# Rolling the unrolled main loops of a fused attention and expert kernel on Trainium2

## The chip, the cores and the metric

The kernel runs on one core of one Trainium2 chip. The metric is the device time of one execution in microseconds. TensorE, VectorE (DVE), ScalarE (ACT), GpSimd (POOL) and SyncE (SP) each run an instruction stream of their own and meet only in semaphores.

## What is computed

One transformer block on x of shape (4, 1024, 256), float32, with 16 heads of 16 channels, relative positions within 4 tokens, and 8 experts of which each token uses 2:

```python
x = L0_attn_hidden_states
xn = _layernorm(x, axis=-1)
x = x + attention(xn) + experts(xn)

# attention
attn_weights = einsum('btd,bsd->bts', q, k) + _rel_to_abs(einsum('btd,md->btm', q, rel_k))
attn_probs = softmax(attn_weights)
attn_output = einsum('bts,bsd->btd', attn_probs, v) + einsum('btm,md->btd', rel_weights, rel_v)

# experts
top_w, top_idx = top_k(softmax(x @ gate_w + gate_b), 2)      # weights divided by their sum
h = silu(einsum('td,edf->tef', x, w1)) * einsum('td,edf->tef', x, w3)
out = einsum('ted,te->td', einsum('tef,efd->ted', h, w2), combine)
```

## The kernel before

Three stages follow one another, each a block in which every engine has a function with its whole program.

`norm_and_project` handles the 4096 tokens in 8 chunks of 512. Per chunk: layer norm on VectorE (`normed`), transposes, the products with Wq, Wk, Wv, transposes back and small products for the relative scores on TensorE, copies on ScalarE, and 14 or so transfers from SyncE that put the rows and the two float16 parts of q and k to DRAM. ScalarE also streams each expert's w1 and w3 through to sum their magnitudes. `chunks` calls the body of each engine with the chunk number n, its parity and n // 2. Each chunk prepares the norm of the next.

`attention` works on 16 groups of 4 heads. Per group TensorE runs a first pass (`pass1`, L714, 32 tiles of 128x1024 as two halves) whose row maxima VectorE takes (L855, in `maxima`), and a second pass (`pass2`, L724 and the masking matmuls of L728, 64 steps) whose results ScalarE turns into exponentials (L910, in `exps`), which TensorE multiplies with the values (L741). The first pass of group g+1 is woven into the second pass of group g. The maxima of a group go through VectorE (L863 to L868), a transpose on TensorE (L759), a copy on ScalarE (L899), and two transfers of SyncE (L577) into rows of `qs`; TensorE waits for these at the head of the group (`pe.wait_ge(m_in, ...)`, the sequencer wait of L775). GpSimd meanwhile forms the window products of the relative scores (L639) and scatters token rows to the experts' slots.

`finish_and_experts` runs 39 slots of 256 token rows, each with one expert's weights; the first 32 slots carry one tile of 128 tokens of the attention's finish each (`stages`), and the parts of a tile are spread over its slot and the next. In a slot, f runs over 8 pieces of the hidden width: TensorE's products `pa` (L1311), ScalarE's Silu (L1436, e_sg), VectorE's product (L1529, e_hT), TensorE's `outputs` two pieces later (L1320). Beside them ScalarE and VectorE split the next slot's weights into two float16 parts (L1397 e_wh, L1507 e_wl) and its columns (L1389 e_xh, L1499 e_xl). ScalarE copies a tile's row of exponentials (L1411, e_e), for which GpSimd waits to form e_xb and e_prod (L1260, L1262). SyncE loads weights ahead; the expert's number comes from a table with `value_load` (L1204). Then `combine` adds the experts' sums.

In the program before, all loops are Python loops: every wait carries a constant and every address but the expert's is a constant. A wait of one engine instruction rides on that instruction; a second wait in a row becomes an instruction of its own on the engine's sequencer (L56, in `after`, or the line of the wait). `nc.disable_value_cache = True` is set, so a value computed from a register is computed again wherever it is used. The bodies are written so that they also take a slot, chunk or group number that is a register (`isinstance(n, int)`).

Of the kernel before, what the change touches and what calls it, by code (L numbers as in the profile page):

```python
# [13 lines left out]
NB, L, E = 4, 1024, 256  # L14
# [6 lines left out]
NC = T // CH  # L21
# [4 lines left out]
NG = NB * H // HG  # L26
# [17 lines left out]
NS = 2 * T // TS + X - 1  # L44
# [8 lines left out]
def after(eng, sem, value):  # L53

    if not (isinstance(value, int) and value <= 0):
        eng.wait_ge(sem, value)  # L56
# [19 lines left out]
def norm_and_project(nc, c, dr, x, Wq, bq, Wk, bk, Wv, bv, rel_k, gate_w, gate_b, band, dst, meta, spare, table, iota_e, slot_expert, size, w1, w3, wsum):  # L76

    with ExitStack() as ctx:
# [62 lines left out]

        def chunks(eng, body):

            for n in range(NC):
                body(n, n % 2, n // 2)

        with nc.Block() as block:
            @block.sync
# [79 lines left out]
            def _(dve):  # L228
# [99 lines left out]
                dve.wait_ge(w_in, 16 * N_LOAD)  # L328
                dve.wait_ge(const_ok, 3)
                chunks(dve, chunk)  # L330

            @block.scalar
# [132 lines left out]
def attention(nc, c, dr, band, bmax, neg, oa, dst, meta, spare):  # L465
# [12 lines left out]
    with ExitStack() as ctx:  # L478
# [49 lines left out]
        def turn(u, n):  # L528

            return (u * XS + n) % B2  # L530
# [28 lines left out]
        with nc.Block() as block:  # L559
            @block.sync  # L560
            def _(sp):
# [30 lines left out]
                def step(g, b2, g2, u, more1=True, more2=True):  # L592

                    maximum(g + 1, 1 - u)
                    if more1:
                        sp.wait_ge(s1_ok, X1 * (g + 2))
                        load1(g + 3, 1 - u)
                    if more2:
                        sp.wait_ge(pv_ok, 2 * TB * (g + 1))
                        load2(g + 2, b2, g2, u)  # L600
# [7 lines left out]
                step(1, 0, 3, 1)  # L608
                for z in range(N_ZERO // 2, N_ZERO):
                    sp.dma_start(zeros[z], zero[:].broadcast_to([P, 6, XE])).then_inc(zero_out, 16)  # L610
                for r in range(NB - 2):
                    for v in range(4):
                        step(4 * r + 2 + v, r + 1, v, v % 2)
                sums = dr["moe"].rearrange("(n p) e -> p n e", p=P)
# [90 lines left out]
            def _(pe):  # L705
# [98 lines left out]
                    pass1(0, 0, n)  # L804
                maximum_rows(0, False)
                group(0, 0, 1, carried=False)
                for g in range(1, NG - 2):
                    group(g, g % 2, g // 2 + 1)
                group(NG - 2, 0, NG // 2, groups_behind=1)
                group(NG - 1, 1, NG // 2, groups_behind=0)  # L810
                values(NG - 1, 1, 2 * TB - 1, 0)
# [71 lines left out]
            def _(act):  # L883
# [18 lines left out]
                def exps(b, v, before=None):  # L902

                    g, u = NG // NB * b + v, v % 2
                    for n in range(XS):
                        k = n // HG
                        act.wait_ge(s2_ok, g * XS + n + 1)
                        if n % HG == 0:
                            after(act, pv_ok, g * 2 * TB + k - BP + 1)
                        nc.scalar.activation(pr[:, k % BP, n % HG], s2[:, turn(u, n)], ACT.Exp,  # L910
                                             scale=SPREAD ** -2).then_inc(exp_ok, 1)
                        if n == 3 and before:
                            copy_sums(g - 1, 1)
                        if n == 8 and before:
                            keep_rows(*before, 1)
                        if n == TB * HG + 3:
                            copy_sums(g, 0)
                        if n == TB * HG + 8:
                            keep_rows(b, v, 0)
                        if n == XS - MLEAD - 1 and not (isinstance(b, int) and g == NG - 1):  # L920
                            keep_maximum(g + 1)
                final = NG // NB - 1
                keep_maximum(0)
                exps(0, 0)
                for v in range(1, final + 1):
                    exps(0, v, (0, v - 1))
                for b in range(1, NB):
                    for v in range(final + 1):
                        exps(b, v, (b, v - 1) if v else (b - 1, final))
                copy_sums(NG - 1, 1)  # L930
                keep_rows(NB - 1, final, 1)

# [151 lines left out]
def finish_and_experts(nc, c, dr, x, Wo, bo, rel_v, band, oa, w1, w3, w2, table, iota_e, slot_expert, wsum):  # L1084
# [5 lines left out]
    with ExitStack() as ctx:  # L1090
# [57 lines left out]
        TSLOTS = NT  # L1148
# [36 lines left out]
        def slots(eng, body):  # L1185


            for s in range(NS):
                body(s, s % 2, s // 2, tiles=s <= TSLOTS)

        def stages(s, u, f, tiles, table):

# [517 lines left out]
```

## Time and profile before

| what | value |
|---|---|
| time, median of 3 runs | 1871.14 us (1868.5 to 1898.64) |
| the profiled execution's own time | 1868.5 us |
| its span in the profile | 1866.8 us |
| granted TensorE clock, mean | 0.945 |
| instructions in the profile | 35,202 |
| TensorE busy | 89% |
| VectorE busy | 78% |
| ScalarE busy | 59% |
| GpSimd busy | 41% |

The page gives an engine's busy time and its share of the span, then groups of instructions by line: the busy time of the group, the mean of one in ns, and the idle time of the engine just before them with what ended it. Waits, branches and register instructions of a sequencer don't count as busy. "PEld" is TensorE's weight load, which overlaps its matmuls.

### The profile page before, as it was taken

What the parts mean: (1) busy time and instruction counts of PE and PEld (TensorE: products, weight loads), DVE (VectorE), ACT (ScalarE), POOL (GpSimd) and SP (SyncE); (2) the same over time, 40 slices, a digit from 0 to 9 for tenths busy, and PEclk for the clock granted to TensorE, in tenths of its full rate; (3) what the DMA queues carried; (4) which work ended last, traced back from release to release, by engine and by line L of the source; (5) the groups of instructions that cost most, each with busy time, mean ns of one, the idle gap of its engine ahead of it and who ended that gap; (6) DMA issues with size and microseconds to landing.
All of it is one profiled execution on the core that took longest, in us unless ns stands there. A gap on an engine that the chain in (4) does not pass through costs nothing. (4 is left out here: it accounts for less than half of the span.)

```text
span 1866.8 us, 35202 instructions
## 1 busy us (share of the span) xinstructions
PE 1660.3 (89%) x13691; PEld 1014.3 (54%) x13691; DVE 1462.1 (78%) x2633; ACT 1097.4 (59%) x2121; POOL 758.6 (41%) x535
## 2 busy tenths in 40 slices
PE   5995248999999999999994999999999999999991
PEld 3774002333333333333332788788887888878880
DVE  3556488888888899988822999989999899997652
ACT  3674005888888888888885554455544555445540
POOL 2000654555555555566100454445444454442120
PEclk9997557999999999999997999999999999999995
DMA  5997744784445545755204677777777777766745
GB/s 164 380 386 268 197 172 99 206 223 103 103 109 113 119 118 113 188 162 155 53 2 173 226 250 246 226 237 230 254 242 217 240 242 246 238 200 192 205 130 185
DMA packets 200806, 355.25 MB, mean 190 GB/s; under 512 B 17008, under 2 KB 147200, under 8 KB 192448
## 3 DMA queue, kind: packets, MB, share of 16 engines
q1 hardware_dynamic: 166240, 238.30, 43.1%
q0 software_dynamic: 25824, 93.73, 17.3%
q10 hardware_dynamic: 8576, 20.97, 2.9%
q8 instruction: 108, 1.77, 0.4%
q14 instruction: 58, 0.48, 0.1%
HBM read 281.47 MB, written 71.22 MB: 189 GB/s over the span
## 5 line engine op out<-in xcount | busy, mean ns | idle before, releaser
L855 DVE CUSTOM_DVE_ANT_0 t_seen<-t_s,hide 128x1024 bf16<-128x1024 f32 x512 | 610.9, 1221 | 82.3 <-PE t_s L714 81.6
L910 ACT ACTIVATE t_pr<-t_s 128x512 f32<-128x512 f32 x1024 | 559.1, 602 | 123.6 <-PE t_s L728 83.7
L714 PE MATMUL t_s<-t_ks,t_qs 48*128 48x512 f16 x1024 | 366.5, 406 | 79.1 <-DVE t_mx L855 55.6
L1436 ACT ACTIVATE e_sg<-e_pa,e_down 128x256 f32<-128x256 f32 x312 | 147.7, 473 | 397.1 <-PE e_pa L1311 392.3
L724 PE MATMUL t_s<-t_qs,t_ks 50*128 50x512 f16 x1024 | 350.0, 388 | 6.8 <-DMA t_qs<-t_mt 5.0
L1507 DVE SCALAR_TENSOR_TENSOR e_wl<-e_ws,e_up,e_wh 128x512 f16<-128x512 f32 x312 | 319.6, 1036 | 13.3
L741 PE MATMUL t_po<-t_pr,t_vx 128*32 128x256 f32 x4096 | 329.5, 394 | 0.1
L1320 PE MATMUL e_py<-e_w2s,e_hT 128*128 128x256 f32 x1248 | 322.9, 382 | 0.7 <-DVE e_hT L1529 0.7
L639 POOL TENSOR_TENSOR t_kw<-t_kw,t_qw 128x2304 f32<-128x2304 f32 x32 | 162.2, 5069 | 248.4 <-issue 180.9
L1311 PE MATMUL e_pa<-e_xh,e_wh 128*128 128x256 f16 x1248 | 239.8, 274 | 25.4 <-DVE e_xl L1499 18.5
L1248 POOL DMA_INDIRECT expert_sums<-e_y,e_token x78 | 140.5, 1801 | 291.7 <-DMA expert_sums<-e_y,e_token 204.8
L1311 PE MATMUL e_pa<-e_xl,e_wh 128*128 128x256 f16 x1248 | 239.1, 273 | 0.0
L1311 PE MATMUL e_pa<-e_xh,e_wl 128*128 128x256 f16 x1248 | 238.9, 273 | 0.0
L1320 PEld LDWEIGHTS e_py<-e_w2s,e_hT 128*128 128x128 f32 x1248 | 213.0, 191 | 22.7 <-DVE e_hT L1529 0.9
L724 PEld LDWEIGHTS t_s<-t_qs,t_ks 50*128 50x128 f16 x1024 | 88.3, 94 | 242.5 <-ACT t_pr L910 139.2
L1529 DVE SCALAR_TENSOR_TENSOR e_hT<-e_pa,e_down,e_sg 128x256 f32<-128x256 f32 x312 | 146.2, 468 | 94.1 <-ACT e_sg L1436 94.1
L1397 ACT ACTIVATE e_wh<-e_ws,e_up 128x512 f16<-128x512 f32 x312 | 217.4, 711 | 0.0
L1311 PEld LDWEIGHTS e_pa<-e_xh,e_wh 128*128 128x128 f16 x1248 | 116.9, 98 | 83.0 <-DVE e_xl L1499 31.2
L714 PEld LDWEIGHTS t_s<-t_ks,t_qs 48*128 48x128 f16 x1024 | 82.6, 94 | 144.5 <-DVE t_mx L855 118.9
L728 PEld LDWEIGHTS t_s<-far,eye 64*128 64x128 bf16 x1152 | 106.2, 97 | 64.4 <-issue 4.0
L728 PE MATMUL t_s<-far,eye 64*128 64x72 bf16 (+2 forms) x1152 | 138.4, 191 | 0.0
L1475 DVE TENSOR_REDUCE e_o<-e_prod 128x128 f32<-128x1152 f32 x64 | 136.5, 2133 | 0.0
(229 smaller groups left out, 1901.1 us busy)
## 6 DMA issues: line engine op xcount, KB each, us to landing
e_ws<-in_L_ffn_w_dram SPq DMA_DIRECT2D x78, 1024.0 KB, 5.3
e_w2s<-in_L_ffn_w_dram SPq DMA_DIRECT2D x39, 1024.0 KB, 6.4
e_vs<-v_rows POOLq DMA_DIRECT2D x32, 1152.0 KB, 6.0
t_kw<-k_rows POOLq DMA_DIRECT2D x22, 1152.0 KB, 9.7
a_wone<-in_L_ffn_w_dram ACTq DMA_DIRECT2D x16, 1024.0 KB, 8.9
t_qs<-q_parts SPq DMA_DIRECT2D x96, 128.0 KB, 4.1
t_ks<-k_parts SPq DMA_DIRECT2D x96, 128.0 KB, 8.0
t_kw<-k_rows SPq DMA_DIRECT2D x10, 1152.0 KB, 6.5
```

The source lines that it names most:

```text
L639: nc.gpsimd.tensor_tensor(held, held, qw[:, u:u + 1, :].broadcast_to([P, NM, E]), ALU.mult).then_inc(mul_ok, 1)
L714: last = nc.tensor.matmul(s1[:, buf, half * CH:(half + 1) * CH], qs[lows, u, h, i * P:(i + 1) * P], ks[lows, u, h, half * CH:(half + 1) * ...
L724: last = nc.tensor.matmul(s2[:, bank, :], ks[highs, u, h, i * P:(i + 1) * P], qs[highs, u, h, half * CH:(half + 1) * CH], start=True, stop ...
L728: last = nc.tensor.matmul(s2[:, bank, a:a + m], c["eye"][SIDE:P, r, :], c["far"][SIDE:P, r, j:j + m], start=False, stop=(x == len(far) - 1 ...
L741: last = nc.tensor.matmul(po[h * VW:(h + 1) * VW, cols], vx[:, u, i, h * VW:(h + 1) * VW], pr[:, k % BP, h, cols], start=(i == 0 and part ...
L855: nc.vector.tensor_tensor_reduce(out=seen[:, buf, :], in0=s1[:, buf, :], in1=c["hide"][:, (TB - 1 - i) * P:(TB - 1 - i) * P + L], scale=1. ...
L910: nc.scalar.activation(pr[:, k % BP, n % HG], s2[:, turn(u, n)], ACT.Exp, scale=SPREAD ** -2).then_inc(exp_ok, 1)
L1311: last = nc.tensor.matmul(pa[:, f % PA, j, :], w[:, u, j, k, f * P:(f + 1) * P], x[:, u, k, :], start=(i == 0), stop=(i == len(parts) - 1))
L1320: last = nc.tensor.matmul(py[:, i, 0:E], hT[:, f, i * P:(i + 1) * P], w2s[:, u, f, :], start=(f == 0), stop=(f == FC - 1))
L1397: nc.scalar.activation(wh[:, u, m, k, cols], ws[:, m, k, cols], ACT.Copy, scale=up[:, m, bass.ds(s, 1)]).then_inc(wh_ok, 1)
L1436: nc.scalar.activation(sg[:, f % 2, :], pa[:, f % PA, 0, :], ACT.Silu, scale=down[:, 0, bass.ds(s, 1)]).then_inc(g_ok, 1)
L1507: nc.vector.scalar_tensor_tensor(out=wl[:, u, m, k, cols], in0=ws[:, m, k, cols], scalar=up[:, m, bass.ds(s, 1)], in1=wh[:, u, m, k, cols] ...
```

## The change

Four unrolled loops are turned into counted loops of the hardware (`Fori(start, end)`, whose body is in the program once). Each body covers an even number of turns, so that double buffers keep fixed names, and the first and last turns stay outside where they differ. In `chunks` that is chunks 2 to 5, in two rounds of two, on SyncE, TensorE, VectorE and ScalarE. In attention it is steps 2 to 9 on SyncE (two rounds of four), groups 1 to 12 on TensorE (six rounds of two), groups 4 to 11 on ScalarE (two rounds of four). VectorE's and GpSimd's attention loops stay unrolled. In `slots` it is slots 3 to 28 (13 rounds of two) and 33 to 36 (two rounds of two), on SyncE, TensorE, VectorE and ScalarE; GpSimd's loop over slots stays unrolled. In the rolled turns the number g, n or s is a register expression, and so are the waits' values and the addresses made from it.

```diff
         def chunks(eng, body):
 
-            for n in range(NC):
-                body(n, n % 2, n // 2)
+            body(0, 0, 0)
+            body(1, 1, 0)
+            with eng.Fori(1, NC // 2 - 1) as b:
+                body(2 * b, 0, b)
+                body(2 * b + 1, 1, b)
+            body(NC - 2, 0, NC // 2 - 1)
+            body(NC - 1, 1, NC // 2 - 1)
...
-                for r in range(NB - 2):
+                with sp.Fori(0, NB - 2) as r:
                     for v in range(4):
                         step(4 * r + 2 + v, r + 1, v, v % 2)
...
-                for g in range(1, NG - 2):
-                    group(g, g % 2, g // 2 + 1)
+                with pe.Fori(0, NG // 2 - 2) as r:
+                    group(2 * r + 1, 1, r + 1)
+                    group(2 * r + 2, 0, r + 2)
+                group(NG - 3, 1, NG // 2 - 1)
...
-                for b in range(1, NB):
-                    for v in range(final + 1):
-                        exps(b, v, (b, v - 1) if v else (b - 1, final))
+                with act.Fori(1, NB - 1) as b:
+                    exps(b, 0, (b - 1, final))
+                    for v in range(1, final + 1):
+                        exps(b, v, (b, v - 1))
+                for v in range(final + 1):
+                    exps(NB - 1, v, (NB - 1, v - 1) if v else (NB - 2, final))
...
-            for s in range(NS):
-                body(s, s % 2, s // 2, tiles=s <= TSLOTS)
+            for s in (0, 1, 2):
+                body(s, s % 2, s // 2)
+            with eng.Fori(1, TSLOTS // 2 - 2) as r:
+                body(2 * r + 1, 1, r)
+                body(2 * r + 2, 0, r + 1)
+            for s in range(TSLOTS - 3, TSLOTS + 1):
+                body(s, s % 2, s // 2)
+            with eng.Fori(TSLOTS // 2, (NS - 3) // 2) as r:
+                body(2 * r + 1, 1, r, tiles=False)
+                body(2 * r + 2, 0, r + 1, tiles=False)
+            for s in (NS - 2, NS - 1):
+                body(s, s % 2, s // 2, tiles=False)
```

## Rows read from the trace of the kernel before

**Rows 1.** The page's first part: busy us, share of the span, instructions.
```profile
PE 1660.3 (89%) x13691; PEld 1014.3 (54%) x13691; DVE 1462.1 (78%) x2633; ACT 1097.4 (59%) x2121; POOL 758.6 (41%) x535
```

**Rows 2.** Busy time in stretches: length, PE, PEld, DVE, ACT, POOL, clock, DMA share, GB/s.
```profile
340.00:780.00 440.00, 430.79 (x4658) 157.62 (x4658) 395.33 (x701) 363.98 (x692) 234.60 (x159) 1.00 0.58 142
...
61.99:78.86 16.87, 16.78 (x90) 12.26 (x90) 9.20 (x36) 10.70 (x18) 0.00 (x0) 1.00 1.06 397
...
1217.88:1238.96 21.08, 20.54 (x146) 16.98 (x145) 19.14 (x31) 10.64 (x24) 10.02 (x7) 1.00 0.75 237
...
1702.30:1720.20 17.90, 17.90 (x133) 15.30 (x132) 11.22 (x22) 9.63 (x19) 3.53 (x2) 1.00 0.65 189
```

**Rows 3.** Groups by line, 330 to 900 us: busy us, mean ns, idle before.
```profile
L855 DVE CUSTOM_DVE_ANT_0 t_seen<-t_s,hide 128x1024 bf16<-128x1024 f32 x416 | 496.2, 1222 | 57.1 <-PE t_s L714 56.5
```

**Rows 4.** Timeline near a group's head, SyncE and TensorE: start us, us, what.
```profile
775.44 1.15 SPq L577 DMA_DIRECT2D t_qs<-t_mt  x2
...
778.20 0.64 PE L741 MATMUL t_po<-t_pr,t_vx 128*32 128x256 f32 x8
778.77 0.39 PE L724 MATMUL t_s<-t_qs,t_ks 50*128 50x512 f16 x1
```

**Rows 5.** By tile t_qs and by line L775 near 779.7 us.
```profile
DMA to landing us min/median/max: 3.1/3.6/4.4
...
L775 PEldq EVENT_SEMAPHORE  x1: 51/51/51, 779.7 to 779.7; - x1
```

**Rows 6.** By line L1204 and L1208, SyncE's register work: ns min/median/max, first and last.
```profile
L1204 SPq TENSOR_LOAD <-table x117: 262/270/516, 998.6 to 1793.4; - x117
L1204 SPq FUSED_REGOPS  x117: 152/152/186, 999.1 to 1793.7; - x117
L1204 SPq SEQ_ASSERT  x117: 18/18/37, 999.4 to 1793.9; - x117
...
L1208 SPq FUSED_REGOPS  x39: 42/42/47, 1002.4 to 1794.0; - x39
L1208 SPq MOVE e_w2s<-in_L_ffn_w_dram x39: 29/29/37, 1002.5 to 1794.1; - x39
```

**Rows 7.** Timeline of SyncE, 1217 to 1220 us.
```profile
1217.88 0.37 SPq L1207 DMA_DIRECT2D e_xr<-slot_rows  x1
1219.00 0.38 SPq L1208 DMA_DIRECT2D e_w2s<-in_L_ffn_w_dram  x1
```

**Rows 8.** By line L56, waits that are an instruction of their own.
```profile
L56 ACTq EVENT_SEMAPHORE  x635: 17/17/38, 49.1 to 1823.1; - x159
L56 PEldq EVENT_SEMAPHORE  x266: 51/51/885, 34.4 to 1811.8; - x133
L56 DVEq EVENT_SEMAPHORE  x94: 21/21/50, 33.2 to 1810.6; - x94
```

**Rows 9.** Waits of TensorE: us in total, times, longest.
```profile
PE e_pa L1311 <- DVE e_xl L1499: 18.5, 32, 1.7
```

**Rows 10.** Timeline of VectorE, ScalarE and GpSimd in two expert slots.
```profile
1218.14 3.57 DVE L1507 SCALAR_TENSOR_TENSOR e_wl<-e_ws,e_up,e_wh 128x512 f16<-128x512 f32 x1
...
1236.21 0.48 DVE L1529 SCALAR_TENSOR_TENSOR e_hT<-e_pa,e_down,e_sg 128x256 f32<-128x256 f32 x1 [0.35 <-ACT e_sg L1436]
1236.82 0.75 DVE L1507 SCALAR_TENSOR_TENSOR e_wl<-e_ws,e_up,e_wh 128x512 f16<-128x512 f32 x1
...
1235.70 0.47 ACT L1436 ACTIVATE e_sg<-e_pa,e_down 128x256 f32<-128x256 f32 x1 [2.42 <-PE e_pa L1311]
...
1217.05 4.11 POOL L1262 TENSOR_TENSOR e_prod<-e_vs,e_e 128x2304 f32<-128x2304 f32 x1
```

**Rows 11.** The page's DMA queues: packets, MB, share of 16 engines.
```profile
q8 instruction: 108, 1.77, 0.4%
q14 instruction: 58, 0.48, 0.1%
```

**Rows 12.** Waits from 40 to 165 us.
```profile
PEld a_pv L443 <- DVE a_vx L266: 3.5, 8, 1.2
```

## Prediction, made before the result was known

> **What bounds the kernel now.** Read the page's busy shares first, then the windows by stage, then in each stage who waits for whom. TensorE is busy 1660.3 us with 13,691 matmuls [rows 1], and in every long stretch it is the fullest engine: 430.79 of 440 us in the middle of attention, 16.78 of 16.87 us in one chunk of the projection, 20.54 of 21.08 us in one expert slot that carries an attention tile, 17.90 of 17.90 us in one without [rows 2]. So the end moves when TensorE's stream is held up, or when something TensorE waits for comes later.
>
> In attention a group takes 44.0 us (ten groups in 440 us: the 4658 matmuls and as many weight loads are 466 of each per group [rows 2]). VectorE's maxima are close behind: 32 per group at 1222 ns are 39.1 us, and it still idles 57 us over the stretch, for TensorE [rows 3]. At the head of a group there is hardly any slack. SyncE issues the two transfers of the maxima row from 775.44 to 776.59 us [rows 4]; such transfers land 3.6 us after issue in the median, and TensorE's sequencer passes its wait at L775 at 779.7 us [rows 5], that is, as the landing comes and not earlier. So the sequencer enters each group with nothing issued ahead.
>
> In an expert slot with a tile TensorE idles 0.54 us [rows 2], for e_xl before the first matmul of the next slot; this wait recurs 32 times for 18.5 us [rows 9]. Behind it is a closed chain: the slot starts, ScalarE's first Silu and its copy of e follow, GpSimd forms e_prod (1217.05 us, 4.11 us long), VectorE's split that meets it takes 3.57 us (from 1218.14 us) where another takes 0.75, and VectorE then works without a gap until its next idle, 0.35 us at 1236.21 us [rows 10]; e_xl is near the end of that run. Whatever is added on this chain is added to the slot. In each of the eight chunks of the projection a weight load of TensorE waits for VectorE's a_vx, 3.5 us in all [rows 12]: again no slack.
>
> **The change part by part.** No arithmetic, transfer, buffer or order changes. Four kinds of thing are added where a loop is rolled: (1) waits whose value is now worked out from the loop's counter, (2) addresses worked out from it, (3) the branch back, (4) the fetch of instructions behind that branch. What goes away is instruction text alone: the two instruction queues moved 1.77 and 0.48 MB in 108 and 58 packets, 0.4% and 0.1% of the DMA engines [rows 11]. That is worth nothing on an engine that doesn't wait for them, so I take 0 for the gain; the other bound is given as a rival.
>
> What one computed value costs. The trace of before has such work on SyncE only. Between the end of one issue (1217.88 + 0.37) and the next (1219.00) lie 0.75 us [rows 7], in which stand a load of 270 ns, register instructions of 152 and 42, an assertion of 18 and a move of 29 [rows 6]: 511 ns of work, and 0.24 us in six gaps, 40 ns each. The 42 ns instruction is the one like ours (a product by a constant), so one value costs 42 + 40 = 82 ns on SyncE. A bare sequencer wait takes 17 ns on ScalarE, 21 on VectorE and 51 on TensorE [rows 8]; scaled so, one value costs 82 ns on ScalarE, about 95 on VectorE and between 82 and 3 x 42 + 40 = 166 ns on TensorE. All of it is the sequencer's work. It costs nothing while the engine has something issued ahead. It costs its full length where two waits stand in a row, or a wait and then a computed address: the first wait holds the sequencer, and the register work of the next comes after the release.
>
> Projection, chunks 2 to 5 (one back branch on each engine). TensorE is full, and DMA is too (share 1.06) [rows 2]. The one place with no slack is a_vx to its matmul: VectorE's two waits and TensorE's one, 0.2 to 0.3 us. The 12 small band additions each get computed addresses, but they fall where VectorE has idle time. 4 x 0.3 us plus one fetch, taken at 2 us and mostly covered: 3 us. Bounds 0 and 10.
>
> Attention, groups 1 to 12 on TensorE (six rounds of two), 4 to 11 on ScalarE, 2 to 9 on SyncE; VectorE and GpSimd keep their text. Per group TensorE gets 123 computed waits (64 for s2 buffers, 32 for s1 buffers, the rest at values, outputs, maxima and head), 10 to 20 us of sequencer time beside 932 instructions in 44.0 us. Whether that fits depends on what one plain instruction costs the sequencer. The rows bound it from above: four and four value matmuls with their loads, 16 instructions, go by in 0.57 us (778.20 to 778.77) [rows 4], 36 ns each, and that is the array's pace, so the sequencer needs at most that. 932 x 36 ns = 33.5 us, with 10 to 20 us more 43.6 to 53.9 us against 44.0. From below it may be far less; I take it that it fits, and keep the excess as a rival. What remains is latency at the head: one computed value after the release of L775 on TensorE (0.08 to 0.17 us), one each on TensorE's maximum transpose and ScalarE's copy ahead of the transfer (0.1 us each), and on ScalarE one value between release and start of every fourth exponential. That is 0.3 to 0.5 us at the head and as much again over the exponentials: 0.8 us x 12 = 10 us. Five back branches on TensorE fall just before the L775 wait, which hides most of a fetch: 0.4 us each, 2 us. Together 12 us, bounds 0 and 12 x 9.9 = 119.
>
> Experts, slots 3 to 28 (13 rounds) and 33 to 36 (2 rounds), on SyncE, TensorE, ScalarE and VectorE. On the closed chain: TensorE's slot head has three waits in a row (e_xl, e_wl, the pa buffer), so two values follow the release of e_xl, 0.16 to 0.33 us; ScalarE's Silu has two waits and a computed scale, two values, 0.16 us; VectorE's run has some 36 values at 95 ns, 3.4 us in a run of over 12, hidden. 0.45 us x 26 = 12 us; bounds 0 and 1 us a slot. In slots 33 to 36 TensorE waits for nothing [rows 2]: 0.
>
> The back branch. 1.77 MB in 108 packets against 27,382 matmuls and loads is one packet per 254 instructions, and each part of the text came once. A body of two groups is 1,864 instructions plus 246 register instructions, over eight packets, so its start is long gone when the branch goes back and has to be fetched anew; the other engines' packets are half as large. The Trainium skill (Runtime: NRT & Kernel Launch, Instruction fetch mechanics) says that a taken branch to text outside the two resident blocks stalls until it is fetched, and that full unrolling is preferred for this; before has no branch back, so its trace doesn't show it. What the fetch costs no row shows. A packet itself takes 0.4% x 16 x 1866.8 / 108 = 1.1 us on TensorE's queue and 0.5 us on the other [rows 11]; a transfer from issue to landing takes 3.1 to 4.4 us [rows 5]. I take 2 us between them. TensorE, with a slot's last matmuls issued ahead, hides that. ScalarE idles 2.42 us there [rows 10]. VectorE doesn't: its last addition of a tile is held by its own chain, so it comes to the branch within 1 us of the 0.35 us idle at 1236.21 and starts hT some 1 to 1.3 us late [rows 10]. The split behind it then falls under GpSimd's 4.11 us instead of ahead of it, and the run before e_xl gets one hT and one split longer: 0.4 + 0.65 = 1.05 us. 12 back branches x 1.05 = 13 us; bounds 0 (text still there, or covered) and 12 x 3.3 us = 40.
>
> Sum: 3 + 12 + 12 + 13 = 40 us. The profiled execution took 1868.5 us (span 1866.8), 2.6 under the median of 1871.1 of the runs shown; 1868.5 + 40 = 1908.5, and against the median scale 1911.
>
> **The rivals.** Hidden: sequencers are far enough ahead, text stays resident, and the computed waits cost only branches: +0 to +12 us, 1875. For it: TensorE never waits for hT, ScalarE idles much in experts. Against it: the two places with no slack.
>
> TensorE's sequencer becomes the bound in attention: if one plain instruction costs 30 ns and one value 166, a group is 28 + 20.4 = 48.4 us, 4.4 more, 53 us for 12; with the rest 1965. It decides from the point where both together pass 44.0 us. Against it: bursts of 36 ns are no sign that issue is at its limit.
>
> A long fetch: at 4.4 us, like a landing under load, VectorE loses 3.3 us at each of 12 branches, and TensorE 1 to 1.5 us at each of 5 in attention: 40 + 7 in place of 15, 1943. For it: DMA is 0.75 busy in the slots [rows 2].
>
> Faster: the split that takes 3.57 us comes out of GpSimd's way, because VectorE is later or earlier than e_prod. TensorE can then gain only its 0.54 us wait, in 26 slots: 14 us, and with the instruction traffic gone from a full DMA at most 1855. It decides if the split's start moves by over 1 us ahead of e_prod; but all that the change adds makes VectorE later.
>
> **How the numbers follow.** Forecast 0.40 (1890 to 1930), hidden 0.24, sequencer-bound 0.14, long fetch 0.17, faster 0.05. The likeliest is 1911 us. Two in ten left out, at the top and below the hidden case, give 1870 to 1965. A measurement of this kernel tells about 2% (37 us) from no change. Slower by over 2% (above 1908.5) are a little over half of the forecast case, all of two rivals: 0.54. Within 2%: 0.43. Faster by over 2% needs 37 us, which not even the last rival gives: 0.03.
>
> **What would show it.** In attention the group period: 44.0 now, 44.8 to 45 by the forecast, over 48 if the sequencer is the bound, with TensorE idle for nothing the profile names. In experts the pairs of slots: one of two at 21.5 us, the next at 22.5, with VectorE's hT late behind each back branch; an equal 21.1 would prove the fetch hidden. Instruction packets: still about 108 if text is fetched each round, a third of that if it stays. Slots 33 to 36 should stay at 17.9 us. I am wrong if the chunks of the projection lose over 2 us each, if a register instruction on TensorE or VectorE is much over 166 ns, or if slots with a tile do not lengthen.

## The result and the profile after

The change made the kernel slower: 1968.3 us median (1957.0 to 2005.4) against 1884.6 for the kernel before, timed beside it on the same chip (1868.5 to 1898.6), and slower by a ratio of 1.051 with a 95% interval of 1.035 to 1.067. The ratio is taken from the fast executions alone (1957.0, 1957.6 and 1978.9 us against 1868.5 and 1871.1), without the slower ones of 2005.4 and twice 1898 us. The median is 3 us above the predicted range of 1870 to 1965 us, with two of the four executions inside it, and the loss is more than twice the 40 us that were forecast. The profiled execution of after took 1957.95 us, 89.4 us more in its span than the one of before (1956.2 against 1866.8).

The page of after, first part, two instruction queues, and three groups of instructions (busy us, mean ns, idle before them and for whom):

```profile
PE 1686.3 (86%) x13691; PEld 1021.1 (52%) x13691; DVE 1472.0 (75%) x2633; ACT 1097.5 (56%) x2121; POOL 750.3 (38%) x535
...
q8 instruction: 92, 1.51, 0.3%
q14 instruction: 51, 0.42, 0.1%
...
L862 DVE CUSTOM_DVE_ANT_0 t_seen<-t_s,hide 128x1024 bf16<-128x1024 f32 x512 | 610.7, 1221 | 146.3 <-PE t_s L719 145.4
...
L729 PE MATMUL t_s<-t_qs,t_ks 50*128 50x512 f16 x1024 | 363.2, 401 | 47.2 <-issue 35.8
...
L1331 PE MATMUL e_pa<-e_xh,e_wh 128*128 128x256 f16 x1248 | 239.6, 274 | 50.2 <-DVE e_xl L1519 43.1
```

Against [rows 1] TensorE is 26 us busier with the same 13,691 matmuls (22 of the 26 us in attention), and the span grew by far more than that. Two idle times stand out: 35.8 us at L729 (pass 2 of attention) put down to "issue", that is, to nothing the profile shows as a releaser; and 43.1 us in the slots for e_xl, which was 18.5 us before [rows 9]. Single durations are unchanged (t_seen 1221 ns, against 1222 in [rows 3]).

To place the 89.4 us, cut the span at two instructions that each stage has once per group or slot: ScalarE's copy t_mt of the maxima, at the head of each of 16 attention groups, and VectorE's e_xl, once in each of 39 slots. By tile, of after (xcount: ns min/median/max, first and last start):

```profile
L906 ACT COPY t_mt<-t_s x16: 258/258/260, 274.7 to 1010.8; 64x128 f16<-64x128 f16 x16
...
L1519 DVE SCALAR_TENSOR_TENSOR e_xl<-e_px,e_xh x39: 671/672/691, 1077.9 to 1896.1; 128x512 f16<-128x512 f32 x39
```

The same of before:

```profile
L899 ACT COPY t_mt<-t_s x16: 258/258/258, 276.7 to 948.9; 64x128 f16<-64x128 f16 x16
...
L1499 DVE SCALAR_TENSOR_TENSOR e_xl<-e_px,e_xh x39: 671/680/691, 1016.4 to 1805.3; 128x512 f16<-128x512 f32 x39
```

| stretch | before, us | after, us | difference | predicted |
|---|---|---|---|---|
| start to first t_mt (projection and first maxima) | 276.7 | 274.7 | -2.0 | +3 |
| first to last t_mt (attention) | 672.2 | 736.1 | +63.9 | +12 |
| last t_mt to first e_xl (its end, routing) | 67.5 | 67.1 | -0.4 | 0 |
| first to last e_xl (expert slots) | 788.9 | 818.2 | +29.3 | +25 |
| last e_xl to the end | 61.5 | 60.1 | -1.4 | 0 |

The slots' total is near the forecast, and by another way than forecast, as will be seen. Attention is five times over it. All of its loss lies in six of the fifteen intervals between maxima. The windows of two neighbouring intervals of after (length, PE, PEld, DVE, ACT, POOL, clock, DMA share), then the first cut at the idle time, then two slots:

```profile
420.99:474.54 53.55, 44.73 (x466) 16.41 (x466) 39.50 (x71) 36.48 (x69) 23.54 (x17) 0.90 0.40 90
474.54:518.70 44.16, 43.14 (x466) 15.90 (x466) 39.53 (x71) 36.33 (x70) 23.72 (x17) 1.00 0.47 109
...
420.99:427.18 6.19, 6.13 (x72) 2.40 (x71) 4.73 (x9) 5.02 (x10) 5.57 (x8) 1.00 0.56 99
427.18:434.78 7.60, 0.00 (x1) 0.01 (x1) 0.73 (x2) 0.07 (x1) 7.44 (x3) 0.63 0.76 200
434.78:439.20 4.42, 4.42 (x33) 1.58 (x34) 2.11 (x3) 2.28 (x4) 3.08 (x6) 0.50 0.29 90
...
1568.66:1590.76 22.10, 20.67 (x144) 16.98 (x144) 19.40 (x31) 10.64 (x23) 10.13 (x6) 1.00 0.72 226
1590.76:1612.96 22.20, 20.67 (x144) 16.98 (x144) 19.49 (x32) 10.63 (x23) 9.73 (x6) 1.00 0.71 225
```

A group costs 44.16 us where nothing happens, 0.2 more than before. The one ahead of it costs 53.55: TensorE stands still for 7.60 us and then works for 4.4 us at half the granted clock, its lower level (1.2 of 2.4 GHz), which is the other 2 us. The six long intervals take 53.6, 58.1, 56.5, 54.3, 53.8 and 51.3 us, 63.6 us together over 44.0 each: the whole loss of attention. In the slots the first interval that holds rolled turns is 22.6 us and all others are 22.1 or 22.2 us by turns, where [rows 2] have 21.08: the two slots of a round are 0.1 us apart, in place of 1.

What TensorE was doing at 427 us is on its sequencer. By line L812, the Fori over pairs of groups on TensorE; then L934, the one on ScalarE; then L1200, the slots (ns min/median/max, first and last start):

```profile
L812 PEldq COMPARE_BRANCH  x6: 83/8394/8772, 425.7 to 929.3; - x6
...
L934 ACTq COMPARE_BRANCH  x2: 40/45/50, 683.2 to 886.6; - x2
...
L1200 PEldq COMPARE_BRANCH  x13: 76/213/247, 1188.9 to 1720.5; - x13
L1200 ACTq COMPARE_BRANCH  x13: 40/45/50, 1191.3 to 1722.7; - x13
L1200 DVEq COMPARE_BRANCH  x13: 50/56/78, 1194.2 to 1725.7; - x13
```

The branch at the end of TensorE's body starts at 425.7 us and takes 8.5 us; the others that go back take 8.7, 8.3, 8.8 and 6.3 us, and the sixth, which falls through, 83 ns. Each sits in one of the long intervals. Each comes 4.7 us after the copy t_mt of its group. In before the sequencer came to its wait at L775 4.54 us after that copy in 13 of the 16 groups, so it reaches this place at nearly the same moment with the branch as it did without. ScalarE's copy in before and in after, and SyncE's transfers of the copied row in after (line L582):

```profile
775.16 0.26 ACT L899 COPY t_mt<-t_s 64x128 f16<-64x128 f16 x1 [0.88 <-PE t_s L759]
...
420.99 0.26 ACT L906 COPY t_mt<-t_s 64x128 f16<-64x128 f16 x1 [0.88 <-PE t_s L764]
...
L582 SPq DMA_DIRECT2D t_qs<-t_mt x32: 508/578/646, 275.0 to 1011.7; - x32
DMA to landing us min/median/max: 1.8/1.8/2.5
```

TensorE's timeline at the first branch back (start us, us):

```profile
426.54 0.64 PE L746 MATMUL t_po<-t_pr,t_vx 128*32 128x256 f32 x8
434.78 0.60 PE L729 MATMUL t_s<-t_qs,t_ks 50*128 50x512 f16 x1 [7.60 <-issue]
```

The eight value matmuls are all that the sequencer had issued ahead. The sixth long interval has no branch of TensorE. It holds ScalarE's only branch back, at 683.2 us; there the branch itself takes 50 ns and the wait stands behind it (ScalarE's timeline):

```profile
683.08 0.60 ACT L917 ACTIVATE t_pr<-t_s 128x512 f32<-128x512 f32 x1 [0.38 <-PE t_s L733]
690.79 1.08 ACT L917 ACTIVATE t_pr<-t_s 128x512 f32<-128x512 f32 x2 [7.11 <-issue]
```

In the slots TensorE's branch back takes 0.21 us. From 1190 to 1720 us the trace has no packet on TensorE's instruction queue (q8), where each of the five rounds after a branch back in attention has ten: the two-slot body stays where it is. A short branch alone would not show this for ScalarE, whose wait in attention stood behind the branch. But the other instruction queue (q14) has three packets in those 530 us, for 13 rounds on three engines, so ScalarE, VectorE and SyncE do not fetch their bodies anew either. Those bodies are 132, 168 and 56 instructions; ScalarE's in attention is 631.

### The profile page after: what moved, and what is told of

Its sections match the earlier page's. It is cut to its first block and busy times, and to the rows that moved or that the text cites. A ratio compares the mean times of both kernels' runs of the same rounds, so it can differ in the third digit from the quotient of the medians.

```text
span 1956.2 us, 41290 instructions
## 1 busy us (share of the span) xinstructions
PE 1686.3 (86%) x13691; PEld 1021.1 (52%) x13691; DVE 1472.0 (75%) x2633; ACT 1097.5 (56%) x2121; POOL 750.3 (38%) x535
## 5 line engine op out<-in xcount | busy, mean ns | idle before, releaser
L862 DVE CUSTOM_DVE_ANT_0 t_seen<-t_s,hide 128x1024 bf16<-128x1024 f32 x512 | 610.7, 1221 | 146.3 <-PE t_s L719 145.4
L719 PE MATMUL t_s<-t_ks,t_qs 48*128 48x512 f16 x1024 | 377.4, 419 | 78.4 <-DVE t_mx L862 53.4
L729 PE MATMUL t_s<-t_qs,t_ks 50*128 50x512 f16 x1024 | 363.2, 401 | 47.2 <-issue 35.8
L746 PE MATMUL t_po<-t_pr,t_vx 128*32 128x256 f32 x4096 | 337.9, 403 | 0.1
L1331 PE MATMUL e_pa<-e_xh,e_wh 128*128 128x256 f16 x1248 | 239.6, 274 | 50.2 <-DVE e_xl L1519 43.1
L729 PEld LDWEIGHTS t_s<-t_qs,t_ks 50*128 50x128 f16 x1024 | 89.8, 95 | 290.4 <-ACT t_pr L917 158.4
L1268 POOL DMA_INDIRECT expert_sums<-e_y,e_token x78 | 129.5, 1661 | 276.6 <-DMA expert_sums<-e_y,e_token 185.7
L733 PEld LDWEIGHTS t_s<-far,eye 64*128 64x128 bf16 x1152 | 110.7, 100 | 72.8 <-issue 19.1
L733 PE MATMUL t_s<-far,eye 64*128 64x72 bf16 (+2 forms) x1152 | 143.8, 197 | 0.0
```

The costliest lines, as they stand in the source:

```text
L719: last = nc.tensor.matmul(s1[:, buf, half * CH:(half + 1) * CH], qs[lows, u, h, i * P:(i + 1) * P], ks[lows, u, h, half * CH:(half + 1) * ...
L729: last = nc.tensor.matmul(s2[:, bank, :], ks[highs, u, h, i * P:(i + 1) * P], qs[highs, u, h, half * CH:(half + 1) * CH], start=True, stop ...
L733: last = nc.tensor.matmul(s2[:, bank, a:a + m], c["eye"][SIDE:P, r, :], c["far"][SIDE:P, r, j:j + m], start=False, stop=(x == len(far) - 1 ...
L746: last = nc.tensor.matmul(po[h * VW:(h + 1) * VW, cols], vx[:, u, i, h * VW:(h + 1) * VW], pr[:, k % BP, h, cols], start=(i == 0 and part ...
L862: nc.vector.tensor_tensor_reduce(out=seen[:, buf, :], in0=s1[:, buf, :], in1=c["hide"][:, (TB - 1 - i) * P:(TB - 1 - i) * P + L], scale=1. ...
L1331: last = nc.tensor.matmul(pa[:, f % PA, j, :], w[:, u, j, k, f * P:(f + 1) * P], x[:, u, k, :], start=(i == 0), stop=(i == len(parts) - 1))
```

## The experiments

My theory after the result: two costs. (A) In attention a body is too long to stay in the engine's instruction memory; its start is fetched again at each branch back, behind other transfers, and the engine stands still. (B) In the slots no fetch happens; the 1.07 us per slot is register work on the closed chain of TensorE, ScalarE and VectorE. Rivals: register work is what slows attention; the fetch happens in the slots too; one engine alone makes the slots longer.

**Loops written out again, each stage by itself.** attn_unrolled is the change with both attention loops of TensorE and ScalarE written out, slots_unrolled the change with the slots written out:

```diff
-                with pe.Fori(0, NG // 2 - 2) as r:
-                    group(2 * r + 1, 1, r + 1)
-                    group(2 * r + 2, 0, r + 2)
-                group(NG - 3, 1, NG // 2 - 1)
+                for g in range(1, NG - 2):
+                    group(g, g % 2, g // 2 + 1)
...
-                with act.Fori(1, NB - 1) as b:
+                for b in range(1, NB):
...
```

```diff
-            with eng.Fori(1, TSLOTS // 2 - 2) as r:
-                body(2 * r + 1, 1, r)
-                body(2 * r + 2, 0, r + 1)
...
+            for s in range(NS):
+                body(s, s % 2, s // 2, tiles=s <= TSLOTS)
```

> The change with TensorE's and ScalarE's attention loops unrolled again (SyncE's stays rolled). Theory F and rival R agree here that attention is back at 44.0 us per group, 1957 - 64 = 1893 us; it tells whether anything of the 64 us belongs to SyncE's loop or to the projection: then it stays above 1900 us.

> The change with the loops over expert slots unrolled on all engines; projection and attention stay rolled. Both theories: slots back at 21.1 us, 1957 - 29 = 1928 us. If the slots also lost time to something outside their own loops (later prefetch of weights), less than 29 us come back.

attn_unrolled: 1920.7 us, ratio to before 1.020 (1.011 to 1.029). slots_unrolled: 1954.5 us, ratio 1.026 (1.014 to 1.038). By these intervals it is unclear for both whether they are more than 2% slower than before. The windows of the middle of attention in attn_unrolled:

```profile
340.00:780.00 440.00, 430.78 (x4656) 157.28 (x4653) 395.07 (x700) 363.98 (x691) 235.62 (x160) 1.00 0.58 143
```

That is [rows 2] to within 0.01 us of TensorE's busy time; from first to last t_mt it takes 671.3 us, and the slots keep their 22.1 us. In slots_unrolled it is the other way round: slots of 21.08 and 17.90 us again, attention 735.5 us as in the change:

```profile
L906 ACT COPY t_mt<-t_s x16: 259/259/260, 274.7 to 1010.2; 64x128 f16<-64x128 f16 x16
...
L1509 DVE SCALAR_TENSOR_TENSOR e_xl<-e_px,e_xh x39: 671/675/692, 1103.0 to 1892.0; 128x512 f16<-128x512 f32 x39
```

The two losses are separate and each belongs to its loops. The spans don't add up as neatly (1908.8 and 1952.7), because the stretch between the stages took 78.9 and 92.8 us instead of 67. There the granted clock fell, as it did in slots_pe4, which has no loop in attention (last section).

**A hint ahead of the branch back.** hinted is the change with the language's hint at the head of the body that its end will branch back, on both attention loops; late_hint has TensorE's hint alone, in the middle of the body, with the counter and the branch of the loop written out by hand for it.

```diff
+def hinted(nc, eng, start, end):
+    return nc.Fori(start, end, engines=OrderedEngineSet([eng.engine]), hint_back_edge=True)
...
-                with pe.Fori(0, NG // 2 - 2) as r:
+                with hinted(nc, pe, 0, NG // 2 - 2) as r:
...
-                with act.Fori(1, NB - 1) as b:
+                with hinted(nc, act, 1, NB - 1) as b:
```

> All five loops rolled as in the change, but the attention loops of TensorE and ScalarE carry a prefetch hint for their branch back, at the top of each round; all else equal. Theory F (the 63.6 us that attention gained are waits for instruction text at those two branches): TensorE's branches back fall from 8.5 us to under 1 us, the group periods that were 51 to 58 us fall to about 44.2, and the whole to about 1957 - 60 = 1897 us. Rival R (the register work itself holds the sequencer back at the head of a round): nothing changes, 1957 us.

> The change, with the prefetch hint of TensorE's attention branch placed between the two groups of a round, some 1,070 instructions ahead of the branch in place of 2,150; ScalarE's loop carries none. If the first hint failed because the fetched text was displaced again before the branch, the branches fall from 8.5 to under 1 us and the time by 40 us or more, to 1915 us. If TensorE's hint does nothing wherever it stands, branches stay at 8.5 us and the time at 1957.

hinted: 1963.6 us, ratio to before 1.042 (1.031 to 1.054). By line, its two loops, and the window of the interval that had ScalarE's stall:

```profile
L817 PEldq BRANCH_PREFETCH_HINT  x6: 36/36/50, 349.1 to 848.7; - x6
L817 PEldq COMPARE_BRANCH  x6: 87/8510/8954, 437.3 to 937.4; - x6
L939 ACTq BRANCH_PREFETCH_HINT  x2: 31/43/55, 497.3 to 701.7; - x2
L939 ACTq COMPARE_BRANCH  x2: 44/54/64, 701.2 to 894.8; - x2
```

```profile
695.41:739.64 44.23, 43.11 (x466) 15.89 (x465) 39.43 (x71) 36.35 (x70) 23.63 (x17) 1.00 0.48 109
```

On ScalarE the hint takes the whole stall away (54.24 us becomes 44.23). That did not shorten attention as a whole in this profile: it takes 735.6 us from first to last t_mt (283.4 to 1019.0), since two earlier intervals came out longer, 61.1 us for the first and 59.1 at a granted clock of 0.80 for the fourth, where the change has 58.3 and 53.55. On TensorE it changes nothing at the head of the body (8.5 us) nor in its middle: late_hint's branches take 8.5, 8.6, 8.8, 8.5 and 5.9 us, and ScalarE's interval, without a hint, 54.7 again. The single execution of late_hint took 1972.6 us (before on that chip: 1891.6); its second interval, which has no branch back, was 55.9 us at a granted clock of 0.82. The theory had 1897 us for hinted and branches under 1 us on both engines, and missed for TensorE. Why TensorE doesn't act on it stays open.

**Each attention loop alone.** pe_attn_unrolled is the change with TensorE's attention loop alone written out (the first edit above without ScalarE's); pe_unrolled_act_hint is that with the hint on ScalarE's loop.

> The change with TensorE's attention loop alone written out; ScalarE's, SyncE's and all loops of the experts stay. My theory: each stall in attention belongs to the branch back of one engine with a body that is not in its instruction memory any more. Then the five long groups of TensorE fall to 44.0 to 44.2 us, and one group stays long, the one with ScalarE's only branch back: 54 us (+10). Attention from first to last maximum 672 + 10 to 12 = 683 us, the slots of the experts as in the change (22.1 us), the span near 1867 + 11 + 29 = 1907, or up to 25 us more where TensorE's clock falls to its lower level at the end of attention, as it did in three profiles so far. The rival (the loops' instruction fetches hold up the data transfers, and with them the groups): the other groups stay above 45 us although TensorE fetches as straight code does.

> The same, and ScalarE's loop over pairs of groups gets the hint at its branch back that took its stall away once. Theory: attention then costs what it does in the kernel before, 672 to 675 us with groups of 44.0 to 44.2, though ScalarE's and SyncE's loops are still there with all their register work. The span near 1867 + 2 + 29 = 1898 us, plus up to 25 us where the clock falls at the end of attention. The rival: the hint's gain in the run with the hint was chance, and group 7 is 54 us again: 1908 us.

pe_attn_unrolled took 1906.1 us and pe_unrolled_act_hint 1897.8, beside 1879.3 for before on the same chip. Two intervals of the first, then the middle of attention of the second:

```profile
598.13:642.20 44.07, 43.09 (x466) 15.62 (x465) 39.42 (x71) 36.37 (x69) 23.64 (x17) 1.00 0.48 109
642.20:696.70 54.50, 48.05 (x466) 17.01 (x465) 39.62 (x71) 36.53 (x69) 23.55 (x17) 0.84 0.37 89
```

```profile
340.00:780.00 440.00, 430.42 (x4650) 156.52 (x4650) 394.15 (x701) 363.36 (x690) 235.44 (x159) 1.00 0.58 142
```

As theory A says (683 us of attention expected for the first, 682.6 measured): TensorE's five long intervals are gone, ScalarE's one stays, and with the hint that goes too. Attention from first to last t_mt is then 672.3 us, before's 672.2, with ScalarE's and SyncE's loops and all their computed waits still in it. So the register work there costs 0.1 us a group (44.07 with it, 43.97 with TensorE's and ScalarE's loops written out); TensorE's own is worth another 0.1 (44.16 with it, 44.07 without). SyncE's loop goes back at 591.5 us in the change, in an interval of 44.17 us, and so costs nothing.

**What the fetch waits for.** TensorE's first instruction packet after the branch starts 5.8 to 6.2 us after it in four of the five cases and 3.1 us in the fifth, which has the shortest branch (6.3 us). Beside the four, GpSimd has just issued its window load of 1152 KB. small_windows is the change with that load cut to 128 KB for all but the first tiles; it leaves out the other rows of the window, so that the relative scores of those tiles are computed from stale rows:

```diff
+            eng.dma_start(kw[:, u, 0:E], k_v[t]).then_inc(came[u], 16)
...
-                        load_window(pool, t + 2, t % 2, win_in)
+                        small_window(pool, t + 2, t % 2, win_in)
```

> The change, with GpSimd's window loads of attention's later tiles cut from nine rows per token to one (1152 KB to 128 KB; the relative scores of those tiles come out of stale rows, so that part of the computation is changed). Theory Q (the fetch behind TensorE's branch back stands behind transfers already queued): the branches of 8.3 to 8.8 us fall to about 6.3 us, what the one branch took that had no window load beside it, or less, and each of those groups is 2 us shorter. Rival P (the fetch itself takes that long whatever else moves): branches stay at 8.5 us.

```profile
L817 PEldq COMPARE_BRANCH  x6: 83/7394/7572, 439.4 to 939.8; - x6
```

The packet now starts 4.3 to 4.4 us after the branch and the branch takes 7.3 to 7.6 us (8.3 to 8.8 with the full load): 1.1 us less, about half of what the theory gave. The load is part of the wait, not all of it. The groups got no shorter by it: the four intervals take 221.4 us together, 221.9 in the change, and the whole run took 1969.7 us. From the start of the packet to the end of the branch it is 2.3 to 3.2 us in all of these cases and in the slots below, so what differs lies ahead of the packet. SyncE's six loads of 128 KB, which it issues in the last 3.5 us before the branch, stand there in all five cases and were not varied.

**The same engine, in the slots.** slots_pe8 and slots_pe4 are the kernel before with TensorE's slots alone in a loop, of eight and of four slots a round, so that nothing else is rolled:

```diff
+            if eng is nc.tensor:
...
+                with eng.Fori(0, 3) as r:
+                    for i in range(8):
+                        body(8 * r + 3 + i, (i + 1) % 2, 4 * r + 1 + (i + 1) // 2)
```

> The kernel before, with only TensorE's loop over slots 3 to 26 rolled, and its body eight slots long (three rounds, two branches back, some 2,540 instructions). Theory F: the body no longer stays in TensorE's instruction memory, so each of the two branches takes about 8 us as in attention, and one slot in eight is 5 to 10 us long; the others are longer than 21.08 us by TensorE's own share of the computed waits, 0.2 to 0.3 us. Rival R: no slot stands out; branches take 0.2 us, as they did with a body of two slots.

> The kernel before, with only TensorE's loop over slots 3 to 26 rolled, body of four slots (six rounds, some 1,270 instructions; a body of two was 640 and stayed in memory, one of eight was 2,540 and did not). Theory F with room for about 2,000 instructions: branches back at 0.2 us, no slot stands out, all at 21.3 us, 1874 us in all. If the room is smaller than this body: branches of about 3.4 us and every fourth slot 3 to 6 us longer, 1890 us or more.

The branches by line in slots_pe8, and the windows of a slot with a branch back, the other such slot, and one without:

```profile
L1191 PEldq COMPARE_BRANCH  x3: 83/3374/3565, 1250.5 to 1600.7; - x3
...
1253.04:1277.76 24.72, 22.17 (x145) 17.96 (x144) 17.86 (x32) 10.65 (x23) 10.00 (x6) 0.93 0.67 209
1426.93:1454.08 27.15, 23.33 (x145) 18.69 (x144) 17.18 (x32) 10.76 (x23) 11.13 (x7) 0.87 0.62 190
1277.76:1299.15 21.39, 20.64 (x146) 16.99 (x144) 19.15 (x32) 10.65 (x23) 10.02 (x6) 1.00 0.69 228
```

In slots_pe4 the branches are short again:

```profile
L1191 PEldq COMPARE_BRANCH  x6: 76/212/234, 1198.3 to 1624.1; - x6
```

With eight slots a round (some 2,540 instructions of TensorE) the branch back stalls, 3.4 and 3.6 us, and its packet starts 1.0 us after the branch: the stall can be made in the slots too, and it is less than half of the 8 us that were expected. It costs the slot 3.4 and 5.9 us, as the clock falls here too. With four slots (some 1,270) it doesn't stall. So a body of 1,270 instructions stays in TensorE's memory, and bodies of 2,540 here and some 2,110 in attention (2,108 records from one branch to the next) do not; the limit between them was not looked for. Single executions took 1878.3 us (slots_pe8) and 1901.5 (slots_pe4). The second was expected at 1874 and lost 25 us at the end of attention, ahead of its loop (last section).

**Who makes a slot longer.** slots_act2 and slots_dve2 are the kernel before with ScalarE's or VectorE's slots alone in a loop of two a round (13 rounds), the same edit with another engine:

> The kernel before, with only ScalarE's loop over slots 3 to 28 rolled (body of two slots). The slots of the change are 1.07 us longer than before; TensorE's computed waits alone gave 0.22. If what is added is register work behind a held wait on the chain slot head, Silu, copy of e, e_prod, ScalarE's own share is 0.2 to 0.4 us per slot, 6 to 10 us in all. Rival: the rest is all VectorE's (its run before e_xl stretched by computed values), and ScalarE's share is under 0.1 us.

> The kernel before with only VectorE's expert slots rolled (13 rounds of two slots). Two single engines have been measured in the same way: TensorE's loop adds 0.22 us to each slot, ScalarE's 0.30 us; the whole change adds 1.07. If the costs of the engines add up, VectorE's share is the rest: slots of 21.08 + 0.55 = 21.6 us, some 14 us over 26 slots, and a span near 1881. If the sum is more than its parts (each engine's late step delays the next in a chain of small crossings), VectorE alone gives 21.3 to 21.4 and the rest belongs to the combination. If VectorE's register work hides beside its own waits, 21.1.

A window of one slot's length in slots_act2, and in slots_dve2:

```profile
1370.00:1391.40 21.40, 20.74 (x146) 17.01 (x145) 19.27 (x31) 10.64 (x23) 10.05 (x7) 1.00 0.74 234
```

```profile
1372.00:1393.70 21.70, 20.53 (x147) 16.98 (x145) 19.39 (x31) 10.63 (x24) 10.82 (x7) 1.00 0.76 238
```

Intervals between e_xl are 21.38 us with ScalarE's loop (+0.30), 21.70 with VectorE's (+0.62) and 21.30 with TensorE's (+0.22, slots_pe4 and slots_pe8). Their sum is 1.14 us; all together, with SyncE's, the change has 1.07. Theory B stands in this: each engine adds its own part to one chain, and the parts add up; SyncE's was not measured by itself. The branch back isn't what costs: slots with and without one are within 0.1 us of each other, in rounds of two and of four. Which of an engine's computed waits and addresses cost it was not separated. The whole runs took 1873.8 and 1889.4 us (before on the same chips: 1891.6 and 1879.3), which is too coarse to show parts of 8 and 16 us: slots_dve2 also spent 49.0 us on its second interval of attention, at a granted clock of 0.90, where before takes 44.0.

## Why the prediction missed

The direction was right, as was the reading that a delay on TensorE or on the slots' chain delays the end. The loss was twice the forecast, most of it by one step.

- **The step that failed: the price of a fetch behind a branch back in attention.** The prediction takes 2 us for it between 1.1 and 4.4 us [rows 5, 11], lets TensorE's wait at L775 hide most of it, charges "0.4 us each, 2 us" for the five on TensorE, and nothing for ScalarE's. Measured: 8.3 to 8.8 us four times and 6.3 once on TensorE, and on ScalarE 7.1 us of idle time. Hiding failed as well: TensorE stood still for 7.60 of 8.49 us, since eight value matmuls were all that had been issued, and then ran 4.4 us at the lower clock. One fetch cost its interval 7.3 to 14.1 us; the six cost 63.6. Two readings of before stand behind the step. The landing of 3.1 to 4.4 us [rows 5] is by tile t_qs and comes from SyncE's loads t_qs<-q_parts of 128 KB; the transfers of the maxima, 8 KB each, land after 1.8 us in after (L582). In before the 64 packets of 256 bytes that carry them run from 776.6 to 777.4 us, over 2 us ahead of L775 at 779.7; in every group they end 0.9 to 2.3 us ahead of it. So the sequencer came to L775 at its own pace, and there was no waiting behind which a fetch could hide. And for a small packet among GpSimd's bulk transfers a nearer row stood among the page's DMA issues (KB each, median us to landing):

```profile
t_kw<-k_rows POOLq DMA_DIRECT2D x22, 1152.0 KB, 9.7
```

With TensorE busy for 43 of the 44 us of a group, a stall of 8 us has no place to be made up.
- **Its own sign would have misled.** The prediction took groups over 48 us, with TensorE idle for nothing the profile names, as the mark of a TensorE bound by its sequencer. The mean interval between maxima is 49.1 us and the idle time is put down to "issue", yet the groups without a branch take 44.2: only the single intervals tell the two apart.
- **Back branches in the slots: 13 us forecast, 0 measured.** The prediction had the body of two slots fetched anew each round, with VectorE late at every second slot (21.5 and 22.5 us by turns). All slots are within 0.1 us of each other but the first, the branches take 0.05 to 0.25 us, and TensorE's queue brings no packet. The Trainium skill (Runtime: NRT & Kernel Launch, Instruction fetch mechanics) has any taken branch outside a window of two pages stall, and also gives TensorE's instruction memory as 2048 instructions. At 254 instructions a packet [rows 1, 11], if a page is one packet, the four-slot body of 1,270 should stall by the two pages; slots_pe4 shows 0.21 us. That a taken branch with a long body stalls, the trace confirms; the two-page limit it does not, and the measurement decides. With the 2048 instructions it agrees: 1,270 stay, some 2,110 and 2,540 do not.
- **Register latency in the slots: 0.45 us a slot forecast, 1.07 measured**, 27 us over 26 slots instead of 12, just above the stated bound of 1 us. TensorE's part was right (0.22, forecast 0.16 to 0.33), ScalarE's was 0.30 instead of 0.16, and VectorE's 0.62 instead of nothing: its computed values, 52 register instructions a slot in the trace of after where the prediction counted some 36, do not all hide in its run. That the slots' total of 29.3 us came near the forecast 25 is luck: 13 of the 25 were for fetches that did not happen. The price of one was fair: register instructions take 55 ns in the median on TensorE and ScalarE and 69 on VectorE, in place of 42 plus a gap of 40.
- **Register latency in attention: 10 us forecast, at most 2 measured** (0.1 to 0.2 us a group where no branch goes back). TensorE's sequencer issues 466 matmuls, as many loads and its computed waits in 44.16 us, so a TensorE bound by its sequencer is ruled out.
- **Projection: 3 us forecast, nothing to be seen** (274.7 us to the first t_mt, against 276.7).
- **Slots 33 to 36** were to stay at 17.9 us and take 18.25 to 18.35, 1.5 us in all, with TensorE idle for only 0.04 to 0.05 us of three of them. This step missed too, at little cost.
- **The rivals.** "A long fetch" had the right mechanism and priced it at 4.4 us, most of it in the slots; it is half of what came, and in the wrong stage. Instruction packets fell from 108 to 92: neither "still 108" nor "a third", since attention's bodies are fetched again and the slots' are not.

The sum as measured: 63.6 us for the six intervals with a fetch, about 1 for the others of attention, 26 x 1.07 = 28 for register latency in the slots, 1.5 in slots 33 to 36. Together 94 us, against 89.4 in the spans; the three stretches without a loss are 3.8 us shorter in the profiled execution of after (table).

## To carry to other kernels

Before rolling a loop, count the instructions of the body on each engine: here 1,270 of TensorE stayed resident and 2,110 did not, and with bodies that did not stay each branch back of TensorE cost 7 to 14 us in attention and 3.4 and 5.9 in the slots. Look up whose landing a row gives before pricing by it; among large transfers a fetch can wait for about as long as they take (8.5 us here, beside loads that land after 9.7). Add the time at the lower clock that follows TensorE's idle. Computed waits cost next to nothing on an engine with work issued ahead, and can cost time on a closed chain of small operations between engines: here 0.2 and 0.3 us on two engines and 0.6 us on VectorE in each slot.

## What was not expected of the hardware

**The hint works on one engine and not on the other.** ScalarE's stall of 7.1 us vanished; TensorE's of 8.5 us stayed, with two places of the hint.

**The same fetch takes 3.4 us in the slots and 8.5 us in attention.** The packet starts 1.0 us after the branch in one and about 6 us after it in the other; cutting GpSimd's 1152 KB load took 1.1 us off the branch and 1.6 off the mean time to the packet (small_windows); the rest stays open.

**TensorE's clock falls while it is fully busy.** In three of the thirteen profiles, that is in slots_pe4, slots_unrolled and attn_unrolled, the end of attention ran at the lower clock, in a stretch where TensorE was hardly idle (0.36 us of the 20 in which the clock fell). The windows of slots_pe4, and of before in the same work:

```profile
950.00:970.00 20.00, 19.64 (x198) 8.09 (x190) 2.43 (x1) 15.91 (x32) 0.00 (x0) 0.88 0.01 2
970.00:990.00 20.00, 20.00 (x119) 3.94 (x111) 0.00 (x0) 9.73 (x18) 0.00 (x0) 0.50 0.00 1
990.00:1010.00 20.00, 20.00 (x107) 5.37 (x103) 0.00 (x0) 11.68 (x22) 0.00 (x0) 0.50 0.00 1
```

```profile
970.00:990.00 20.00, 19.38 (x186) 6.51 (x186) 0.00 (x0) 17.73 (x34) 0.00 (x0) 1.00 0.00 1
```

At clock 0.50 TensorE gets through 107 to 119 matmuls in 20 us instead of 186. The stretch from the last t_mt to the first e_xl takes 92.4 us there, against 67.5 in before, and nothing in slots_pe4 differs from before until later. Such a loss of 25 us is most of the distance between the lowest and the highest time of before (1868.5 and 1898.6); that its cause is the same there was not profiled. It is why the experiments above are read by stages and not by totals.
